# Two-pass routed kernel: the second pass's stages set two to four slots later

### What does this kernel compute?

```python
# layer 1: x is (32, 512, 512)
dec = layernorm(x) @ w[512:]            # one number per token
enc = ctx @ w[:512]                     # one number per context position
x = x + (dec[:, :, None] + enc[:, None, :] + bias)
# layer 2
h = layernorm(x)
chosen = argmax(h @ gate_w.T)           # one of 8 experts
x = x + (h + h @ expert_w[chosen].T)
```

### What does the change do?

Tile 0 is gathered in slot 26 where it was 24, squared in slot 29 (25), mixed in 33 (29), normalised in 37 (33), multiplied in 39 (35), finished in 40 (36) and scattered in 41 (37). The first pass's slots stay. The stage that writes a step's context scores into a table moves one slot. The number of tiles, buffers and instructions of each stage stays.

```diff
-GATHER, SQUARE_X, MIX, NORM, MULTIPLY, FINISH, SCATTER = 24, 25, 29, 33, 35, 36, 37
-ROWS_AT = 17
+GATHER, SQUARE_X, MIX, NORM, MULTIPLY, FINISH, SCATTER = 26, 29, 33, 37, 39, 40, 41
+ROWS_AT = 18
```

### What does the profiler show before the change?

One profiled execution on the slowest core, in us unless ns is written; L12 is line 12 of the kernel. 1 busy time (PEld: TensorE's weight loads), 2 busy tenths in 40 slices (PEclk: granted clock), 3 DMA queues, 4 the chain that ended last, 5 costly groups with the idle time before them and its releaser, 6 DMA issues. The chain is left out here.

```text
span 895.7 us, 15844 instructions
## 1 busy us (share of the span) xinstructions
PE 605.2 (68%) x3864; PEld 293.4 (33%) x3864; DVE 443.3 (49%) x1343; ACT 453.9 (51%) x977; POOL 436.8 (49%) x507
## 2 busy tenths in 40 slices
PE   3312124859494949495877869694949583999895
PEld 1100001324241424152433334242425241444452
DVE  1144533446372736363635445363726373677662
ACT  1143524446372726363646455463727372778771
POOL 1311555446455554656364636454554655554632
PEclk9655555869696979798897979796969797999998
DMA  8954455447365656464665556474543233333310
GB/s 340 420 189 165 113 161 192 138 141 236 121 211 157 205 160 215 121 229 136 201 167 188 179 168 197 134 237 130 190 131 107 79 113 72 114 115 112 96 68 33
DMA packets 58981, 145.10 MB, mean 162 GB/s; under 512 B 32780, under 2 KB 33036, under 8 KB 49680
## 3 DMA queue, kind: packets, MB, share of 16 engines
q0 software_dynamic: 25776, 67.47, 24.2%
q10 hardware_dynamic: 8352, 60.82, 20.5%
q1 hardware_dynamic: 24768, 15.80, 5.7%
HBM read 112.22 MB, written 35.76 MB: 165 GB/s over the span
## 5 line engine op out<-in xcount | busy, mean ns | idle before, releaser
L535 ACT ACTIVATE hiT<-ps_lnT 128x512 f16<-128x512 f32 x135 | 80.5, 596 | 304.8 <-remote 181.3
L406 POOL DMA_INDIRECT out<-res,meta x135 | 134.8, 998 | 178.0 <-DVE res L1025 78.5
L712 PE MATMUL ps_mm<-w_hi,loT 128*128 x540 | 207.4, 384 | 9.6 <-issue 9.6
L712 PE MATMUL ps_mm<-w_hi,hiT 128*128 x540 | 209.6, 388 | 4.9 <-issue 4.6
L712 PE MATMUL ps_mm<-w_lo,hiT 128*128 x540 | 207.9, 385 | 4.1 <-issue 4.1
L691 PE MATMUL ps_lnT<-cst,ln 128*128 128x128 f32 x540 | 90.3, 293 | 154.3 <-DVE loT L1017 141.3
L1025 DVE SCALAR_TENSOR_TENSOR res<-ps_mm,pick_scale,x 128x512 f32<-128x512 f32 x135 | 100.8, 747 | 183.2 <-remote 110.9
L399 POOL DMA_INDIRECT x_got<-in_x,meta x136 | 145.3, 1069 | 92.2 <-DMA meta<-queue 44.7
L388 POOL DMA_INDIRECT queue<-payload,entry x128 | 130.0, 1016 | 96.9 <-DVE entry L895 54.0
L1010 DVE SCALAR_TENSOR_TENSOR x<-x_got,delta,ps_bcast 128x512 f32<-128x512 f32 x136 | 100.8, 741 | 83.8 <-remote 60.2
L691 PEld LDWEIGHTS ps_lnT<-cst,ln 128*128 128x128 f32 x540 | 66.0, 149 | 191.2 <-ACT ln L527 115.9
(11 more groups left out here) (115 smaller groups left out, 521.5 us busy)
## 6 DMA issues: line engine op xcount, KB each, us to landing
c_in<-in_ctxT ACTq DMA_DIRECT2D x29, 1024.0 KB
x_in<-in_xT ACTq DMA_DIRECT2D x29, 1024.0 KB
x<-in_w_T SPq DMA_DIRECT2D x6, 1024.0 KB, 16.6
c_in<-in_ctxT SPq DMA_DIRECT2D x3, 1024.0 KB
x_in<-in_xT SPq DMA_DIRECT2D x3, 1024.0 KB
meta<-queue SPq DMA_DIRECT2D x136, 2.5 KB, 3.0
x_got<-in_x,meta POOLq DMA_INDIRECT x136
out<-res,meta POOLq DMA_INDIRECT x135
```

Source lines behind the costliest of these rows:

```text
L406: pool.indirect_dma_start(out_rows, bass.IndirectOffsetOnAxis(ap=meta[:, n, 0:1].bitcast(U32), axis=0), res[:, k, :], None, bounds_check=N ...
L535: nc.scalar.activation(hiT[:, n % 2, :], ps_lnT[:, :], ACT.Copy).then_inc(hi_set, 1)
L712: last = nc.tensor.matmul(ps_mm[:, n % 2, :], lhs[:, n % 2, xs], w[:, bass.ds(e, 1), here].rearrange("p a h -> p (a h)"), start=(k == 0), ...
```

### How long did it take before?

| what | value |
|---|---|
| time, median of three (lowest to highest) | 894.42 us (887.8 to 898.46) |
| the profiled execution's own time | 897.54 us |
| its span | 895.7 us |
| TensorE (PE) busy | 605.2 us (68%) |
| VectorE (DVE) busy | 443.3 us (49%) |
| ScalarE (ACT) busy | 453.9 us (51%) |
| GpSimd (POOL) busy | 436.8 us (49%) |
| DMA | 145.10 MB, mean 162 GB/s |

### What did the forecast say?

The prediction took TensorE to set the pace for half of each step, with a stall in the queue-write slots in the other. Lost overlap of +7.8 us less 2 to 3 us of slack gave about +5 us: 899.5 us, range 882 to 914.

### Did it help?

| what | before | after |
|---|---|---|
| median, measured side by side | 891.14 us | 905.17 us |
| lowest to highest | 887.8 to 898.46 us | 900.2 to 908.91 us |
| span of the profiled execution | 895.7 us | 903.1 us |
| TensorE busy | 605.2 us | 612.2 us |
| VectorE / ScalarE / GpSimd busy | 443.3 / 453.9 / 436.8 us | 440.0 / 451.8 / 439.6 us |

The account below looks back on a forecast made before the run.

Parts of the forecast that it names:

- The stall per step stays: In the slots of the eight queue writes, which stay put, one stall per step was expected as before.
- The other half of the step stays full: In a step's first window mid-run, TensorE was taken to set the pace, busy for all of its 24.00 us.
- Four slots of lost overlap cost 7.8 us: Before the first multiply, four added slots at 2.6 us, less four scores saved at 0.64 us: +7.8 us.
- Slack for the gather gives 2 to 3 us: While the pipeline fills and drains, two more slots for the gather cut ScalarE's 36.3 us of row waits by 2-3 us.
- The way to the other side: ScalarE's row waits start or lengthen each step's stall; two of three of 36.3 us go: about 878 us; over 1% faster: 0.22.

### Why the forecast time held and its reasons did not

**The main cause.** The change made TensorE wait for ScalarE in one slot of every step. The transposed one-hots and the rows of the context table share a PSUM tile. Before, ScalarE copied the one-hots out one slot ahead of the table rows; after, both stand in the same slot, and TensorE waits 27.0 us in 14 waits where it waited 0.0. VectorE finishes one tile in each slot, and the mean distance between two finishes grows most in that slot, from 3.87 to 5.91 us. The nine steps (of eight slots) from slot 59 to slot 131 grow from 424.8 to 440.8 us, of which nine waits of 1.66 us are 14.9. With the three one-hot stages two slots later and the table rows back in slot 17, so that the copy comes one slot ahead again, the kernel took 862.59 us beside the changed kernel's 903.73 us, and in another group of runs 0.9807 of the kernel before; the distance is 3.87 or 3.88 us again.

The Trainium skill ("Perfetto Trace Analysis", section "Matmuls") says that independent matmul groups should rotate through different PSUM banks, so that ScalarE or VectorE empties one while the next group runs. Both groups here write one tile, and the 27.0 us is what the trace shows for it once the slots coincide; no run gave them separate banks.

**The number.** 899.5 us was forecast, about 5 us over the median then known, with a range of 882 to 914 us. 905.17 us was measured, and 1.39% over the kernel beside it is 12.4 us on 891 us. The time lies in the range, but by luck: one term had the wrong sign and another was left out. The outcome that was given the largest chance, within 1% at 0.45, did not come; slower by over 1%, which came, had 0.33.

**"The stall per step stays" was right.** TensorE, VectorE and ScalarE still stand still while GpSimd writes the queues: TensorE was busy for 10.12 of 20.00 us there.

**"The other half of the step stays full" is the step that failed.** The forecast named no new cost there: it took the full half (24.00 of 24.00 us busy) to be unchanged, since no stage's work changed. After the change TensorE was busy for 22.34 of 24.00 us there, and the 1.66 us missing are its wait for the copy. It looked at the distances along a tile's way through the stages. It did not look at the stages that meet in a buffer from two different passes, although the diff moved the table rows by one slot and the one-hot stages by two.

**"Four slots of lost overlap cost 7.8 us" was wrong in sign.** With all stages four slots later, and every distance as before, the time was 0.9854 (0.9788 to 0.9919) of the kernel before. The forecast had 10.4 us for four slots without a multiply, less 2.6 us of scores. The first finish came at 177.7 us where it had come at 165.1 (170.3 in a second profile of the kernel before), so the 10.4 us are about right. But slot 59 came 15.0 us earlier, since four fewer tiles stand before it, and the end took only 12.8 us more. The sum left out what the four slots had cost before. VectorE's finishes in slots 37 and 40 of the kernel before, and the first finish, in slot 40, with all stages four slots later:

```profile
169.45 0.74 DVE L1025 SCALAR_TENSOR_TENSOR res<-ps_mm,pick_scale,x 128x512 f32<-128x512 f32 x1
...
195.73 0.75 DVE L1025 SCALAR_TENSOR_TENSOR res<-ps_mm,pick_scale,x 128x512 f32<-128x512 f32 x1 [2.58 <-issue]
```

```profile
177.70 0.75 DVE L1026 SCALAR_TENSOR_TENSOR res<-ps_mm,pick_scale,x 128x512 f32<-128x512 f32 x1 [0.16 <-PE ps_mm L713]
```

Before, the three slots took 26.3 us, because the eight queue writes of slots 36 to 38 (167.7 to 183.1 us) and their stall lay between the first finishes. With all stages later the writes ran from 158.8 to 171.6 us, ahead of the first finish, and slot 40 was done 18.0 us earlier. So one stall falls into the fill. The traces show this; no run tried it by itself.

**"Slack for the gather gives 2 to 3 us" had the right direction.** ScalarE's wait for rows fell by 9 us, from 36.3 to 27.4. With the gather alone back to one slot ahead of the square, the changed kernel went from 903.73 to 919.73 us, so its place was worth 16 us there, and where the one-hot stages stood apart from the table rows it was worth about 4 us (892.02 against 888.02, with runs that overlap), near the 2 to 3 of the forecast. The rest works through the same tile: a late row delays the copy on which TensorE waits, and behind the longer waits TensorE's granted clock was lower (0.67 of full speed over 4 us behind a wait of 2.11 us, 1.00 behind one of 1.66), so that the distance between the two finishes grew from 5.90 to 6.99 us.

**The way to the other side** was that ScalarE's waits start the stall, for 878 us. The stall did not shrink when those waits fell: the mean distances before the finishes in slots 6, 7 and 0 are 25.2 us together before and 24.9 after. So this was not it. A time below 878 us was in reach, but with the copy and the table rows kept apart (862.59 us in one group, 888.02 in another).

**GpSimd's new wait** of 43.1 us for the mix looked larger than TensorE's and cost little or nothing: with 12 row buffers it was gone and the kernel took 906.72 us, 18.7 us more than the one with the one-hot stages moved. In a second profile of the changed kernel it was only 7.7 us, and the nine steps took 438.2 us against 440.8.

**What stays open** is the size. The slot of the table rows takes 2.0 us more a step, and the nine steps 16.0 us more in all. The start and the end of the run got 9.1 us shorter together. But moving the one-hot stages gave 41 us beside the changed kernel, and only 7.4 us (906.72 to 899.3) where there were 12 row buffers. Of the 41 us, the nine steps hold 38.6 (438.2 to 399.6 us), of which 18.3 lie in the slot of the table rows and 14.9 in the stalled ones (6, 7 and 0 of a step). The intervals count runs within a group, and do not cover what differs between groups. The edit also moves three stages and the table rows at once; no run gave the one-hots and the table rows separate tiles in the changed slots, which would part TensorE's wait from other effects of the new places.

### What carries over to other kernels?

When stages are moved in a hand-made schedule, list the buffers that two chains share, and compute the slots of the last read and the next write modulo the period. A distance that goes from one slot to zero makes the in-order engine wait for everything that the other engine has ahead in that slot. Then look at the window that was full before: a change that moves no work shows there first. A large wait on an engine that is not the bottleneck can be nearly free, as 43.1 us on GpSimd were, while 27.0 us on TensorE were not.

### What was not expected of the hardware?

- From 455 to 470 us in the profile before, GpSimd issues 12 indirect DMAs back to back. TensorE keeps its pace at first; from 462 us on its last four matmuls start 0.7 to 1.4 us apart instead of 0.21, and ScalarE and VectorE run nothing for 14.5 and 10.1 us. The profile calls what they wait for "remote" or "issue". A stall there was in every kernel here, with a mean gap of 9.7 to 15.3 us before the finish in slot 6. What they wait for was not tried.
- The same kernel took 888.02 us in one group and 862.59 us in the next, four executions each within 5 us and 7 us. The nine steps took 428.2 and 399.6 us, and the difference lies in the slots of that stall and next to it.
- TensorE's granted clock falls with the stall: 0.96 in the full half of a step and 0.75 in the stalled one, as a mean over 24 us of its levels of 1.2 and 2.4 GHz. The first transposes and table products behind a stall take 1.09 and 0.63 us where they otherwise take 0.60 and 0.38. A wait of 2.11 us in the good half was followed by 0.67 over 4 us, one of 1.66 us by 1.00.
